# Attention and experts on eight cores: own value buffer, expert tables in front, one group on ScalarE's queue, early pieces regrouped

## The chip, the cores and the metric

The kernel runs on the 8 cores of one Trainium2 chip. Each core takes two of the sixteen sequences and exchanges nothing with the others. The metric is the device time of the slowest core, in microseconds; the figure of a kernel is the median of several runs. Each core has TensorE (matmuls), VectorE, ScalarE and GpSimd, SyncE, which here only issues DMAs, and 16 DMA engines.

## The reference

The input x has 16 sequences of 512 tokens with 128 channels. The layer computes, in float32:

```
xn = layernorm(x)
Q, K, V = xn W^T + b + (xn A^T) B^T / 8        # 16 heads of 8 channels
scores = Q K^T / sqrt(8) + slope[head] * (pos_k - pos_q)
a = softmax(scores) V;  o = a Wo^T + bo + (a Ao^T) Bo^T / 8
x1 = x + xn + rezero * o
yn = layernorm(x1)
p = softmax(yn gate_w + gate_b);  w = p where among the top 2 of 8 experts, else 0
out = x1 + sum over experts e of w[e] * (relu(yn w1[e] + b1[e]) w2[e] + b2[e])
```

## The kernel before, in words

**Groups and steps.** The heads of one sequence form 4 groups of 4 heads; two sequences give 8 groups, numbered 0 to 7. A group has 4 steps, one for each block of 128 queries, so there are 32 steps. Each step has two sides (two heads each); this text counts sides from 0, side = 2 t + 0 or 1 for slot t. In a side TensorE computes two score tiles of 128 x 512 (`score`, line 617) into banks 0 to 3, and VectorE reduces both to row maxima in one instruction (line 947). Six slots later (`LAG`) the transposed scores of the step are computed (`score_t`, line 632) with the negative maximum as an extra row, ScalarE takes the exponential (line 835), and one and a half slots after that they are multiplied with the values (`weigh`, line 650) into the context bank.

**Stacks.** Queries and keys of a group lie as stacks of 128 partitions, `Qst` and `Kst`. Each head has 32 rows: three kinds of parts (high, high and low for one, high, low and high for the other), which together carry float32 precision through the fast format, and a kind of constant and maximum rows. Group 0 is built by VectorE (line 1067). The other groups come from whole projections: TensorE projects Q or K of all heads (`project_whole`, line 606), ScalarE writes it in full and in its high part (`split_hi`, lines 811 and 812), GpSimd the low part (`split_lo`, line 431), and SyncE copies 32 partitions at a time into the stacks (`place_group`, line 365): six DMAs of 64 KB for a group. The index m of a projection runs over K and Q of sequence 0 (0, 1) and of sequence 1 (2, 3). The constant rows come from HBM, are cast by GpSimd (line 464) and placed by SyncE (line 345). The row maxima of a group are turned by TensorE (line 547), negated in full and high part by ScalarE (line 826), GpSimd makes the low part (line 459), and SyncE places both (line 377). The transposed scores of a group wait for these two DMAs.

**Order.** Each engine has a program written out by hand, executed in order, with semaphores between them. SyncE's DMA program before: x of sequence 0, the small weights, x of sequence 1, biases, gate and expert biases; constants of sequence 0; groups 1 and 2; then for each k the two maxima pieces of group k and group k + 4, and after the first maxima also group 3, the constants of sequence 1, and the expert tables `w1` and `w2` (1 MB each, lines 382 and 383). ScalarE's queue issues four loads at the start, the constants last, which waits for x of sequence 0.

**Early pieces.** Between the sides of the first slots TensorE does the preparation that is left (`fill_side`): projection 1 in slot 0, values of sequence 0 in slot 1 (`v_half`, line 522), the transpose of the normalised sequence 1 in slot 2 (line 511), projections 2 and 3 in slots 3 and 4, values of sequence 1 in slot 5. ScalarE copies each out: `copy_v` writes to `full`, the buffer that also holds the projections 0 and 1, so it waits until GpSimd's `split_lo` has read them. GpSimd's order is: constant cast, the Newton steps and the four normalising instructions for sequence 1 (`normalise_x1`, lines 440 to 446), `split_lo` of 0 and 1, values, and so on. `keep_warm` (line 680) issues matmuls whose result nobody reads.

**After the attention** come the gate and the experts: `hidden` (lines 673 to 675), relu (line 895), `expert_out` (line 763), and the weighted sum on VectorE (line 1019). The change leaves them alone.

Of the kernel before, what the change touches and what calls it, by code (L numbers as in the profile page):

```python
# [88 lines left out]
def small_in_slot(t):  # L89

    names = {-1: ["xn0"], 1: ["v0"], 2: ["xn1"], 5: ["v1"], 25: ["ctx0_0"], 26: ["ctx0_1"], 27: ["attn0"],
             29: ["out0"], 35: ["x2_0"], 36: ["gate0"]}.get(t, [])
    if t >= QT and t % QT == 0 and t // QT <= STEPS // QT:
        names = [f"max{t // QT - 1}"] + names
    return names
# [15 lines left out]
V_IN_SLOT = (1, 5)  # L111
WHOLE_IN_SLOT = {0: 1, 3: 2, 4: 3}
# [47 lines left out]
def layer(nc, d, out):  # L160
    with ExitStack() as ctx:
# [39 lines left out]
        nr = sb("nr", [P, 4, B * QT])  # L201
        full = sb("full", [P, 4, S])
# [81 lines left out]
        def v_copy(b):  # L284
            return full[:, b, :]
# [41 lines left out]

        block = ctx.enter_context(nc.Block())
# [3 lines left out]
        def _(sp):  # L332
# [19 lines left out]
            sp.dma_start(b2[:, :], d["b2"]).then_inc(b_in, 16)  # L352
            sp.wait_ge(consts_ready, 1)
            place_consts(0)

            def place_group(k):

                b, g = k // G, k % G
                heads = slice(PART_ROWS * g, PART_ROWS * (g + 1))
                for i, (stack, parts) in enumerate(((Kst[b], (whole_hi, whole_lo, whole_hi)), (Qst[b], (whole_hi, whole_hi, whole_lo)))):  # L360
                    m = 2 * b + i

                    sp.wait_ge(parts_ready[b], i + 1)
                    for n, part in enumerate(parts):
                        sp.dma_start(stack[n:P:KINDS, g, :].bitcast(F32), part[heads, m, :].bitcast(F32))\  # L365
                          .then_inc((k_placed, q_placed)[i][k], 16)

            for k in range(1, G - 1):
                place_group(k)

            for k in range(STEPS // QT):
# [7 lines left out]
                if k == 0:  # L379
                    place_group(G - 1)  # L380
                    place_consts(1)
                    sp.dma_start(w1[:, :, :], d["w1"].rearrange("e c h -> c e h")).then_inc(w1_in, 16)
                    sp.dma_start(w2[:, :, :], d["w2"].rearrange("e (k p) c -> p (e k) c", p=P)).then_inc(w2_in, 16)
                if k + G < GROUPS:
                    place_group(k + G)
# [9 lines left out]
        def _(pool):  # L395
# [38 lines left out]
            def normalise_x1():  # L434
# [9 lines left out]
                link(pool.tensor_scalar(c, mv[:, QT:, 0], -1.0, None, ALU.mult))  # L444
                for q in range(QT):
# [745 lines left out]
```

## Time and profile before

| | us |
|---|---|
| median of 3 runs | 196.36 (195.36 to 197.42) |
| profiled execution | 194.51 |
| its span on the slowest core, core 3 | 192.7 |
| spans of the eight cores | 187.4, 183.7, 183.2, 192.7, 186.6, 183.1, 188.4, 183.4 |
| busy on core 3: TensorE, VectorE, ScalarE, GpSimd | 176.5, 128.2, 106.1, 34.1 |

The span runs from the first to the last instruction of a core. The mean clocks that TensorE was granted on the eight cores, as shares of 2.4 GHz, are 0.914, 0.923, 0.931, 0.875, 0.914, 0.959, 0.916 and 0.933. A busy TensorE is not one at its peak: the same matmuls take longer at a lower clock. In a timeline "x2" means that neighbouring instructions of the same kind are shown merged, the first number is the start, the second the busy time, and the bracket at the end is the idle time before it and what ended that.

### The profile page before, as it was taken

The numbers are of one execution on the slowest core, as the hardware profiler recorded it, in microseconds if no ns is written. First come the engines' busy times: TensorE is split into PE (matmuls) and PEld (weight loads), VectorE is DVE, ScalarE is ACT, GpSimd is POOL, SyncE is SP. The second block draws the span as 40 slices with busy tenths as digits, with TensorE's granted clock in tenths as the row PEclk, the third lists the DMA queues.
The fourth block names the chain that finished last, engine by engine and source line by source line (L and its number), as shares of the span: only waits on it lengthen the run. The fifth ranks groups of instructions, "written<-read, shape, count | busy, mean of one in ns | idle before, by whom it ended". The sixth has DMA issues, their size and how long they took to land.

```text
span 192.7 us, 3403 instructions; the slowest of 8 cores (183.1 to 192.7 us)
## 1 busy us (share of the span) xinstructions
PE 176.5 (92%) x1291; PEld 100.6 (52%) x1291; DVE 128.2 (67%) x288; ACT 106.1 (55%) x201; POOL 34.1 (18%) x49
## 2 busy tenths in 40 slices
PE   7788779898399989998999989999999999999991
PEld 2333435432122334433444433445999999898891
DVE  1867876677166799999998993327629966423442
ACT  0425332766256799999789799822443625452320
POOL 8037932735003900000000000000000000000000
PEclk9999965555555699999999999859999999999999
DMA  3724132769310201100000000000000000100001
GB/s 96 177 55 82 41 108 62 150 160 301 101 44 5 82 3 53 32 7 0 5 3 5 0 7 1 3 0 0 2 3 0 0 3 0 54 0 3 0 2 54
DMA packets 8083, 8.22 MB, mean 43 GB/s; under 512 B 1721, under 2 KB 6017, under 8 KB 7938
## 3 DMA queue, kind: packets, MB, share of 16 engines
q1 hardware_dynamic: 7696, 7.40, 14.8%
q10 hardware_dynamic: 370, 0.60, 1.3%
q8 instruction: 10, 0.16, 0.4%
q14 instruction: 7, 0.06, 0.1%
HBM read 3.67 MB, written 0.52 MB: 22 GB/s over the span
## 4 chain that ended last, share of the span: by engine, by line
PE 65%; SPq 14%; DMA 7%; DVE 4%; POOL 4%; ACT 2%; issue 2%; DVEq 0%; POOLq 0%
PE PS L650 17%; PE PS L763 15%; PE PS L632 14%; SPq L365 11%; PE PS L673 5%; PE PS L675 4%; PE PS L674 4%; DMA probs<-in_consts 4%; PE PS L516 3%; DVE rowmax L947 3%; DMA x_in<-in_x 2%; ACT probs L835 1%; PE PS L511 1%; POOL const_rows L464 1%; SPq L377 1%
## 5 line engine op out<-in xcount | busy, mean ns | idle before, releaser
L947 DVE TENSOR_REDUCE rowmax<-PS 128x2 f32<-128x1024 f32 x64 | 75.3, 1220 | 18.4 <-PE PS L617 18.1
L835 ACT ACTIVATE probs<-PS 128x512 f32<-128x512 f32 x128 | 67.7, 595 | 19.7 <-PE PS L632 18.8
L650 PE MATMUL PS<-probs,V 128*32 128x256 f32 x512 | 47.8, 452 | 1.7 <-ACT full L843 1.7
L632 PE MATMUL PS<-Qst,Kst 32*128 32x512 f32 x128 | 41.8, 575 | 4.6 <-DMA Qst<-nm_lo 3.5
L617 PE MATMUL PS<-Kst,Qst 32*128 32x512 f32 x128 | 37.7, 590 | 1.7 <-DMA Qst<-whole_lo 0.7
L632 PEld LDWEIGHTS PS<-Qst,Kst 32*128 32x128 f32 x128 | 17.5, 210 | 33.3 <-ACT probs L835 14.2
L895 ACT ACTIVATE probs<-PS,b 128x512 f32<-128x512 f32 x28 | 19.2, 688 | 21.3 <-PE PS L675 20.7
L1019 DVE SCALAR_TENSOR_TENSOR x_in<-PS,weight,x_in 128x128 f32<-128x128 f32 x56 | 15.8, 344 | 20.2 <-PE PS L763 20.1
L763 PEld LDWEIGHTS PS<-w,probs 128*128 128x128 f32 x224 | 26.8, 192 | 1.0
L763 PE MATMUL PS<-w,probs 128*128 128x128 f32 x224 | 27.0, 275 | 0.0
L650 PEld LDWEIGHTS PS<-probs,V 128*32 128x32 f32 x512 | 11.0, 116 | 20.8 <-ACT probs L835 11.1
L617 PEld LDWEIGHTS PS<-Kst,Qst 32*128 32x128 f32 x128 | 14.0, 214 | 6.3 <-issue 3.5
L673 PE MATMUL PS<-whole_hi,w_hi 128*128 128x512 f32 x32 | 14.7, 459 | 0.0
L459 POOL TENSOR_TENSOR nm_lo<-nm_whole,nm_hi 16x128 fp32r<-16x128 f32 x8 | 3.6, 446 | 62.3 <-ACT nm_hi L826 62.3
L674 PE MATMUL PS<-whole_lo,w_hi 128*128 128x512 f32 x32 | 13.1, 409 | 0.0
L675 PE MATMUL PS<-whole_hi,w_lo 128*128 128x512 f32 x32 | 13.1, 409 | 0.0
L680 PE MATMUL PS<-warmer 128*128 128x512 bf16 x23 | 7.0, 460 | 1.4 <-DVE warmer L903 1.4
L673 PEld LDWEIGHTS PS<-whole_hi,w_hi 128*128 128x128 f32 x32 | 6.3, 198 | 3.1 <-issue 1.6
L675 PEld LDWEIGHTS PS<-whole_hi,w_lo 128*128 128x128 f32 x32 | 6.3, 197 | 1.6
L976 DVE TENSOR_SCALAR w<-PS,b 128x512 f32<-128x512 f32 x4 | 2.9, 751 | 5.9 <-PE PS L675 5.9
L674 PEld LDWEIGHTS PS<-whole_lo,w_hi 128*128 128x128 f32 x32 | 6.4, 199 | 0.8
L606 PE MATMUL PS<-xnT,WT 128*128 128x256 f32 (+1 forms) x14 | 6.5, 556 | 0.1
(104 smaller groups left out, 144.7 us busy)
## 6 DMA issues: line engine op xcount, KB each, us to landing
w<-in_w SPq DMA_DIRECT2D x1, 1024.0 KB, 10.0
Kst<-whole_hi SPq DMA_DIRECT2D x14, 64.0 KB, 2.1
Qst<-whole_hi SPq DMA_DIRECT2D x14, 64.0 KB, 2.1
x_in<-in_x SPq DMA_DIRECT2D x2, 256.0 KB, 5.1
probs<-in_consts ACTq DMA_DIRECT2D x1, 512.0 KB, 7.8
out<-x_in SPq DMA_DIRECT2D x2, 256.0 KB, 2.3
Kst<-whole_lo SPq DMA_DIRECT2D x7, 64.0 KB, 2.1
Qst<-whole_lo SPq DMA_DIRECT2D x7, 64.0 KB, 2.1
```

What stands on the lines that cost most here:

```text
L365: sp.dma_start(stack[n:P:KINDS, g, :].bitcast(F32), part[heads, m, :].bitcast(F32))\
L617: pe.matmul(PS[:, j, :], Qst[b][rows, g, q * P:(q + 1) * P], Kst[b][rows, g, :], start=True, stop=True)\
L632: pe.matmul(st_bank(J * w + i), Kst[b][rows, g, q * P:(q + 1) * P], Qst[b][rows, g, :], start=True, stop=True).then_inc(st_ready, 1)
L650: last = pe.matmul(ctx_bank[32 * j:32 * j + 32, queries], values[:, at:at + 32], probs[:, w % PROBS_RING, j, queries], start=first, stop=l ...
L673: pe.matmul(bank, w1_hi[:, e, cols], x_hi[b], start=True, stop=False)
L674: pe.matmul(bank, w1_hi[:, e, cols], x_lo[b], start=False, stop=False)
L675: pe.matmul(bank, w1_lo[:, e, cols], x_hi[b], start=False, stop=True).then_inc(hidden_ready, 1)
L763: last = pe.matmul(bank[:, q * C:(q + 1) * C], h(FC * n + c)[:, q * P:(q + 1) * P], w2[:, FC * e + c, :], start=c == 0, stop=c == FC - 1)
L835: act.activation(probs[:, w % PROBS_RING, B_HEADS[i], :], st_bank(n), ACT.Exp)\
L895: act.activation(h(m), hidden_bank(m), ACT.Relu, bias=chunk_bias(m)).then_inc(h_ready, 1)
L947: dve.reduce_max(rowmax[k % 2][:, 2 * p:2 * p + 2, q], PS[:, 2 * p:2 * p + 2, :], AX_X).then_inc(max_taken, 1)
L1019: last = dve.scalar_tensor_tensor(out=acc[b][:, q, :], in0=PS[:, Y_BANK + n % Y_RING, q * C:(q + 1) * C], scalar=weight[b][:, q, e:e + 1], ...
```

## The change

The values get their own buffer (`v_in`), and `copy_v` loses its wait. GpSimd no longer normalises sequence 1: after the Newton steps it computes a shift (-mean times scale), and ScalarE does the four normalising instructions, between the splits of projection 1 and the values. The two expert tables are issued right behind the front loads of SyncE, ahead of the constants. `place_group` becomes a function for any engine; it issues the high parts as soon as they exist and the low part after its own wait; group 2 is issued from ScalarE's queue in slot 2. The early pieces are placed by side instead of by slot: projection 1 on sides 0 and 1, values on 2 and 3, the transpose on 4, projection 2 on 5 and 6, projection 3 on 7 and 8, values of sequence 1 on 9 and 10; on sides 11 to 14 two filler matmuls each. 

```diff
--- before.py
+++ after.py
@@ -88,7 +88,7 @@
 
 def small_in_slot(t):
 
-    names = {-1: ["xn0"], 1: ["v0"], 2: ["xn1"], 5: ["v1"], 25: ["ctx0_0"], 26: ["ctx0_1"], 27: ["attn0"],
+    names = {-1: ["xn0"], 1: ["v0"], 2: ["xn1"], 4: ["v1"], 25: ["ctx0_0"], 26: ["ctx0_1"], 27: ["attn0"],
              29: ["out0"], 35: ["x2_0"], 36: ["gate0"]}.get(t, [])
     if t >= QT and t % QT == 0 and t // QT <= STEPS // QT:
         names = [f"max{t // QT - 1}"] + names
@@ -108,8 +108,10 @@
     return SMALL.index(name)
 
 
-V_IN_SLOT = (1, 5)
-WHOLE_IN_SLOT = {0: 1, 3: 2, 4: 3}
+V_FROM_SIDE = (2, 9)
+XN1_SIDE = 4
+WHOLE_FROM_SIDE = {1: 0, 2: 5, 3: 7}
+WARM_SIDES = {11: 2, 12: 2, 13: 2, 14: 2}
 
 
 def ring_tiles():
@@ -199,6 +201,8 @@
         stats = sb("stats", [P, B * QT, 6])
         mv = sb("mv", [P, B * QT, 2])
         nr = sb("nr", [P, 4, B * QT])
+        shift = sb("shift", [P, QT])
+        v_in = sb("v_in", [P, B, S])
         full = sb("full", [P, 4, S])
         lo_rows_hi = sb("lo_rows_hi", [P, 2, S], F32R)
         Qst = [sb(f"Qst{b}", [P, G, S], F32R) for b in range(B)]
@@ -282,7 +286,7 @@
         stored = sem("stored")
 
         def v_copy(b):
-            return full[:, b, :]
+            return v_in[:, b, :]
 
         def whole_bank(m):
             return PS[:, (CTX_BANK, RING_BANKS[0], RING_BANKS[1], CTX_BANK)[m], :]
@@ -324,6 +328,21 @@
         def st_bank(n):
 
             return PS[:, DRAIN_BANKS[n % J] if in_drain(n) else ring_bank(n), :]
+
+        def place_group(eng, k):
+
+            b, g = k // G, k % G
+            heads = slice(PART_ROWS * g, PART_ROWS * (g + 1))
+            for i, (stack, his, lo) in enumerate(((Kst[b], (0, 2), 1), (Qst[b], (0, 1), 2))):
+                m = 2 * b + i
+
+                eng.wait_ge(hi_ready, m + 1)
+                for n in his:
+                    eng.dma_start(stack[n:P:KINDS, g, :].bitcast(F32), whole_hi[heads, m, :].bitcast(F32))\
+                       .then_inc((k_placed, q_placed)[i][k], 16)
+                eng.wait_ge(parts_ready[b], i + 1)
+                eng.dma_start(stack[lo:P:KINDS, g, :].bitcast(F32), whole_lo[heads, m, :].bitcast(F32))\
+                   .then_inc((k_placed, q_placed)[i][k], 16)
 
         block = ctx.enter_context(nc.Block())
 
@@ -350,23 +369,12 @@
             sp.dma_start(gate_b[:, :], d["gate_b"].broadcast_to([P, E])).then_inc(gate_in, 16)
             sp.dma_start(b1[:, :], d["b1T"]).then_inc(b_in, 16)
             sp.dma_start(b2[:, :], d["b2"]).then_inc(b_in, 16)
+            sp.dma_start(w1[:, :, :], d["w1"].rearrange("e c h -> c e h")).then_inc(w1_in, 16)
+            sp.dma_start(w2[:, :, :], d["w2"].rearrange("e (k p) c -> p (e k) c", p=P)).then_inc(w2_in, 16)
             sp.wait_ge(consts_ready, 1)
             place_consts(0)
 
...
-            for k in range(1, G - 1):
-                place_group(k)
+            place_group(sp, 1)
 
             for k in range(STEPS // QT):
                 b, g, m = k // G, k % G, k % 2
@@ -377,12 +385,10 @@
                     sp.dma_start(Qst[b][row:P:HEAD_ROWS, g, :].bitcast(F32), part[:, :].bitcast(F32))\
                       .then_inc(negmax_placed[m], 16)
                 if k == 0:
-                    place_group(G - 1)
+                    place_group(sp, G - 1)
                     place_consts(1)
-                    sp.dma_start(w1[:, :, :], d["w1"].rearrange("e c h -> c e h")).then_inc(w1_in, 16)
-                    sp.dma_start(w2[:, :, :], d["w2"].rearrange("e (k p) c -> p (e k) c", p=P)).then_inc(w2_in, 16)
                 if k + G < GROUPS:
-                    place_group(k + G)
+                    place_group(sp, k + G)
 
             for b in range(B):
 
@@ -431,7 +437,7 @@
                 pool.tensor_tensor(whole_lo[:, m, :], full[:, m, :], whole_hi[:, m, :].bitcast(F32), ALU.subtract)\
                     .then_inc(parts_ready[m // 2], 1)
 
-            def normalise_x1():
+            def scales_of_x1():
 
                 var, y, a, c = (nr[:, i, QT:] for i in range(4))
                 pool.wait_ge(x1_seed, 2)
@@ -441,10 +447,8 @@
                     link(pool.tensor_tensor(a, a, var, ALU.mult))
                     link(pool.tensor_scalar(a, a, -0.5, 1.5, ALU.mult, ALU.add))
                     link(pool.tensor_tensor(y, y, a, ALU.mult))
-                link(pool.tensor_scalar(c, mv[:, QT:, 0], -1.0, None, ALU.mult))
-                for q in range(QT):
-                    last = pool.tensor_scalar(xn[1][:, q, :], x_in[1][:, q, :], c[:, q:q + 1], y[:, q:q + 1], ALU.add, ALU.mult)
-                last.then_inc(x1_normalised, 1)
+                link(pool.tensor_tensor(c, mv[:, QT:, 0], y, ALU.mult))
+                link(pool.tensor_scalar(shift[:, :], c, -1.0, None, ALU.mult))
 
             def scale_by_rezero():
                 pool.wait_ge(rest_in, 16 * 3)
@@ -462,7 +466,7 @@
             pool.wait_ge(v_clear, 2 * B)
             pool.wait_ge(consts_in, 16)
             pool.tensor_copy(const_rows[:, :], consts).then_inc(consts_ready, 1)
-            normalise_x1()
+            scales_of_x1()
             split_lo(0)
             split_lo(1)
             place_v(0)
@@ -697,18 +701,22 @@
                 project_first(n)
             project_whole(0)
 
-            def fill_side(t, side):
-
-                if t in WHOLE_IN_SLOT:
-                    project_whole(WHOLE_IN_SLOT[t], side)
-                for b, at in enumerate(V_IN_SLOT):
-                    if t == at and side == 0:
+            def fill_side(n):
+
+                for m, first in WHOLE_FROM_SIDE.items():
+                    if n - first in (0, 1):
+                        project_whole(m, n - first)
+                for b, first in enumerate(V_FROM_SIDE):
+                    if n == first:
                         fill(f"v{b}")
                         v_half(b, 0)
-                    if t == at and side == 1:
+                    if n == first + 1:
                         pass_small(f"v{b}")
-                if t == 2 and side == 0:
+                if n == XN1_SIDE:
                     pass_small("xn1")
+                if n in WARM_SIDES:
+                    pe.wait_ge(hi_ready, WHOLE)
+                    keep_warm(WARM_SIDES[n], CTX_BANK)
 
             for t in range(SLOTS):
                 w = t - LAG
@@ -732,8 +740,7 @@
                         weigh(unit // 2, unit % 2)
                     if side == 0 and names and names[0].startswith("max"):
                         pass_small(names.pop(0))
-                    if t < LAG:
-                        fill_side(t, side)
+                    fill_side(2 * t + side)
                     if t == STEPS + LAG and side == 0:
                         hidden(EARLY_IN_SLOT[t])
                 if t >= LAG:
@@ -814,7 +821,6 @@
             def copy_v(b):
                 act.wait_ge(small_filled, small_before(f"v{b}") + 1)
 
-                act.wait_ge(parts_ready[0], b + 1)
                 act.activation(v_copy(b), small_of(f"v{b}"), ACT.Copy).then_inc(small_emptied, 1)
 
             def negate_max(k):
@@ -834,6 +840,13 @@
                     act.wait_ge(probs_used, 2 * (w - PROBS_RING + 1))
                 act.activation(probs[:, w % PROBS_RING, B_HEADS[i], :], st_bank(n), ACT.Exp)\
                    .then_inc(probs_ready, 1)
+
+            def normalise_x1():
+                act.wait_ge(x1_newton, 4 * NEWTON + 2)
+                for q in range(QT):
+                    last = act.activation(xn[1][:, q, :], x_in[1][:, q, :], ACT.Identity, bias=shift[:, q:q + 1],
+                                          scale=nr[:, 1, QT + q:QT + q + 1])
+                last.then_inc(x1_normalised, 1)
 
             def copy_ctx(c):
                 act.wait_ge(probs_used, 2 * 2 * QT * (c + 1))
@@ -868,12 +881,19 @@
                 if b_step:
                     exp_tile(w, 2)
                     exp_tile(w, 3)
-                if t in V_IN_SLOT:
-                    copy_v(V_IN_SLOT.index(t))
+                for side in range(2):
+                    done = 2 * t + side - 1
+                    if done in V_FROM_SIDE:
+                        copy_v(V_FROM_SIDE.index(done))
+                    if 2 * t + side == XN1_SIDE:
+                        copy_small("xn1", xnT[1][:, :])
+                    for m, first in WHOLE_FROM_SIDE.items():
+                        if done == first:
+                            split_hi(m)
+                    if 2 * t + side == 1:
+                        normalise_x1()
                 if t == 2:
-                    copy_small("xn1", xnT[1][:, :])
-                if t in WHOLE_IN_SLOT:
-                    split_hi(WHOLE_IN_SLOT[t])
+                    place_group(act, 2)
                 if t == 38:
                     exp_logits(0)
 
```

## Rows read from the trace of the kernel before

**Rows 1.** The page of core 3: span line, and TensorE's granted clock in 40 slices, in tenths.
```profile
span 192.7 us, 3403 instructions; the slowest of 8 cores (183.1 to 192.7 us)
...
PEclk9999965555555699999999999859999999999999
```

**Rows 2.** The cores view: span and mean granted clock.
```profile
core 5: 183.1 us, clock 0.959
...
die 0 (median of its cores): 185.6 us, clock 0.918
die 1 (median of its cores): 185.0 us, clock 0.925
```

**Rows 3.** Timeline of TensorE, core 3: start, busy, engine, line, what; transposes M0 to M2.
```profile
27.30 0.38 PE L547 MATMUL PS<-ident,rowmax 128*16 128x128 f32 x1
...
42.03 0.38 PE L547 MATMUL PS<-ident,rowmax 128*16 128x128 f32 x1
...
59.83 0.38 PE L547 MATMUL PS<-ident,rowmax 128*16 128x128 f32 x1
```

**Rows 4.** Timeline of TensorE, core 5: transposes M1 to M3.
```profile
38.13 0.38 PE L547 MATMUL PS<-ident,rowmax 128*16 128x128 f32 x1
...
55.32 0.28 PE L547 MATMUL PS<-ident,rowmax 128*16 128x128 f32 x1
...
65.02 0.28 PE L547 MATMUL PS<-ident,rowmax 128*16 128x128 f32 x1
```

**Rows 5.** Timeline of VectorE, core 3: the first five reductions.
```profile
16.87 5.75 DVE L947 TENSOR_REDUCE rowmax<-PS 128x2 f32<-128x1024 f32 x5 [0.49 <-PE PS L617]
```

**Rows 6.** Timeline of SyncE's DMA issues, core 3: start and length of the issue.
```profile
6.15 1.66 SPq L352 DMA_DIRECT2D b<-in_b  x1
...
21.24 0.47 SPq L365 DMA_DIRECT2D Kst<-whole_hi  x1
...
24.24 0.58 SPq L365 DMA_DIRECT2D Qst<-whole_lo  x1
...
35.73 1.11 SPq L382 DMA_DIRECT2D w<-in_w  x1
37.03 1.32 SPq L383 DMA_DIRECT2D w<-in_w  x1
38.40 7.23 SPq L365 DMA_DIRECT2D Kst<-whole_hi  x1
...
49.42 0.56 SPq L377 DMA_DIRECT2D Qst<-nm_lo  x1
```

**Rows 7.** Timeline of TensorE, core 3: the first matmul behind the second maxima.
```profile
51.12 0.79 PE L632 MATMUL PS<-Qst,Kst 32*128 32x512 f32 x2 [3.49 <-DMA Qst<-nm_lo]
```

**Rows 8.** DMA issues, core 3: KB each, and us from issue to landing.
```profile
Kst<-whole_hi SPq DMA_DIRECT2D x14, 64.0 KB, 2.1
...
probs<-in_consts ACTq DMA_DIRECT2D x1, 512.0 KB, 7.8
```

**Rows 9.** Timeline of GpSimd, core 3: constant cast, normalising, low parts.
```profile
12.61 1.88 POOL L464 CAST const_rows<-probs 64x2048 fp32r<-64x2048 f32 x1 [7.72 <-DMA probs<-in_consts]
...
18.25 1.73 POOL L446 TENSOR_SCALAR xn<-x_in,nr 128x128 f32<-128x128 f32 x4
...
19.95 2.49 POOL L431 TENSOR_TENSOR whole_lo<-full,whole_hi 128x512 fp32r<-128x512 f32 x2
```

**Rows 10.** Timeline, core 3: the copy of values 0, side 8, side 12.
```profile
21.31 0.60 ACT L818 ACTIVATE full<-PS 128x512 f32<-128x512 f32 x1 [1.52 <-POOL whole_lo L431]
...
26.58 0.79 PE L617 MATMUL PS<-Kst,Qst 32*128 32x512 f32 x2 [0.75 <-DMA Qst<-whole_lo]
...
34.94 0.88 PE L632 MATMUL PS<-Qst,Kst 32*128 32x512 f32 x2 [0.78 <-ACT full L818]
```

**Rows 11.** The page's groups: the filler matmuls of before.
```profile
L680 PE MATMUL PS<-warmer 128*128 128x512 bf16 x23 | 7.0, 460 | 1.4 <-DVE warmer L903 1.4
```

**Rows 12.** Stretch of core 3 (PE, PEld, DVE, ACT, POOL busy; clock; DMA; GB/s).
```profile
52.00:66.00 14.00, 14.00 (x97) 3.88 (x93) 9.81 (x8) 9.06 (x18) 5.17 (x3) 0.50 0.17 47
```

More of the change, by code:

```diff
@@ L352, in _ @@
             sp.dma_start(b2[:, :], d["b2"]).then_inc(b_in, 16)
+            sp.dma_start(w1[:, :, :], d["w1"].rearrange("e c h -> c e h")).then_inc(w1_in, 16)
+            sp.dma_start(w2[:, :, :], d["w2"].rearrange("e (k p) c -> p (e k) c", p=P)).then_inc(w2_in, 16)
             sp.wait_ge(consts_ready, 1)
             place_consts(0)
[L356 to L366, printed above, removed]
-            for k in range(1, G - 1):
-                place_group(k)
+            place_group(sp, 1)
             for k in range(STEPS // QT):
```

## The prediction

> **What bounds the kernel now.** I read the page first, then the spans of the cores, then the timelines of TensorE, SyncE, GpSimd and ScalarE up to 70 us, and the DMA landings. The metric is the slowest core: core 3 spans 192.7 us, core 5 183.1 us, with the same instructions; core 5 has a mean clock of 0.959, the median cores of the two dies 0.918 and 0.925 [rows 1, 2]. The clock line of the page says where the 9.6 us are: nine slices at half clock between 26 and 66 us and one more near 130 us [rows 1]. To follow this I use the eight small transposes of line 547 as milestones. M0 comes after the first eight half steps ("sides") of scores, M1 after sixteen, and so on. On core 3 they stand at 27.3, 42.0 and 59.8 us [rows 3]; on core 5, which kept its clock longer, M1 to M3 stand at 38.1, 55.3 and 65.0 [rows 4]. So eight sides at full clock and with no stall take 9.7 us (65.02 - 55.32), and from M2 to the end core 5 takes 183.1 - 55.3 = 127.8 us. Core 3 takes 192.7 - 59.8 = 132.9, that is 5.1 more, for its half clock up to 66 us and near 130.
>
> Two losses sit before M2. First, core 3 needs 14.7 us for M0 to M1. One reduction on VectorE takes 1.15 us (5.75 for five [rows 5]), so at full clock these eight sides are bound by little else; at half clock TensorE is the bound. Second, M1 to M2 takes 17.8 us. Here SyncE issues the two expert tables at 35.7 and 37.0, and its next DMA issue lasts 7.23 us [rows 6]. The row maxima of the second group are queued behind that and behind five further pieces; the low half is issued at 49.42, though M1 was done at 42.4. TensorE waits 3.49 us for it, until 51.12 [rows 7]. Core 5, further ahead, loses more: its M1 to M2 is 17.2 us against 9.7.
>
> **The change part by part**, in core 3's times.
>
> *Expert tables first.* They are now issued behind the front loads of SyncE, the last of which ends at 6.15 + 1.66 = 7.8 us [rows 6]. Before, the queue was held from 35.73 to 45.67, 9.9 us [rows 6]; so it is held until about 17.8. The lower bound is no more than the two issues (2.7 us), the upper one all that lies between 35.73 and the low half at 49.42, 13.7 us, so until 21.5. I take 9.9, the row of the same two instructions. The constants are cast at 12.61 to 14.5 [rows 9], and their two placements slip from 14.5 to 17.8; nothing on TensorE needs them before side 8. Gone is the whole wait before M2. What is late next is the second maximum itself: SyncE now places groups 3 and 4 and the second constants (14 issues) after the first maxima, 14 x 0.60 = 8.4 us, the pitch being (24.24 - 21.24) / 5 [rows 6]. From about 30.6 that ends at 39.0, the two maxima pieces go at 39.0 and 39.6 and land near 41.9, where side 20 wants them at about 41.2. I charge 0.7 us. Bounds: 0 if the issues pack closer, 3.5 as in the row of before.
>
> *The load of constants beside the tables.* It lands 7.8 us after 4.67 [rows 8], at 12.5, and the tables begin to be issued at 7.8. No row shows a table beside it. Lower bound 0: it was issued first. Upper bound: from 10 us on it shares the engines equally, so the last 2.5 us become 5, and everything on GpSimd comes 2.5 us later; 1.4 us of it is paid by the next part, and side 8 and the first weights lose about 1 us. I take 0.2, nearer to "issued first", since the small loads issued on SyncE between 4.7 and 6.2 did not stop it.
> The Trainium skill, "DMA: Bandwidth & Descriptors", section "Queues, rings and completion order", says that each DMA engine takes turns between queues that hold work. By that rule the upper bound applies and the sum is 1 us higher; the rows of before can't decide it.
>
> *GpSimd.* The four normalising instructions leave it: 18.25 to 19.95, 1.7 us [rows 9]. One tiny instruction (0.28 us of pitch) comes in. The low halves start 1.4 us earlier, at 18.5. ScalarE takes the four: at some 0.2 us each, 0.9 us, between the split of the second projection and the copy of the values. That copy waited 1.52 us for GpSimd, from 19.8 to 21.3 [rows 10]; with its own buffer the wait is gone. It starts at 20.7 instead of 21.3: 0.6 us gained on the path to the second transpose, and TensorE's gap there shrinks.
>
> *Group 1.* High parts go before the low parts exist. Issues run from 17.8: two constants, two high K, low K at 20.3, two high Q, low Q at 22.1. With 2.1 us to land [rows 8] plus 0.6 for the tail of the tables ahead of it: 24.8. Before, low Q went at 24.24 and side 8 waited 0.75 us for it until 26.58 [rows 6, 10]. Now VectorE sets side 8; M0 moves from 27.3 to 16.87 + 8 x 1.15 + 0.1 = 26.2, a gain of 1.1.
>
> *Group 2 on ScalarE's queue.* Six issues at 0.6 us hold ScalarE for 3.6 us from 23.3 to 26.9. SyncE needs them no more, so the first maxima no longer queue. But on ScalarE the split of projection 2 is queued behind them: 26.9 to 28.2; then the copies of the first maxima to 28.7, then the split of projection 3 to 29.9, then the copy of values 1 to 30.6. GpSimd's low half of the maxima waits for the split of projection 2 too (28.2 to 29.5, then 0.45), is issued at 30.0 and lands at 31.7. So side 12 starts at about 31.8, against 34.94 on core 3 [rows 10]. All pieces before it, moved one side forward, are hidden in this time; their work is unchanged. If ScalarE's issues cost double, side 12 comes 3.6 us later; if nothing, some 1 us earlier.
>
> *Fillers.* Eight matmuls of 460 ns at most [rows 11] in sides 11 to 14. They lie in slots where TensorE has no weighing yet, so they cost nothing at full clock, at most 8 x 0.46 = 3.7 us at half clock, where TensorE is the bound. I take 0 in the full-clock sum.
>
> **The sum at full clock.** Side 12 at 31.8, four sides and the transposes 5.0: M1 at 36.8 (before 42.0). M2 at 36.8 + 9.7 + 0.7 = 47.2 (before 59.8). The end at 47.2 + 127.8 = 175.0. Constants 0.2. Outside the span lie 194.5 - 192.7 = 1.8 us. So 177.0 us. The profiled execution is at 194.5, 1.9 below the median of 196.4; I compare with the median and do not add the difference, since it is of the size of one stretch at half clock.
>
> **The clock.** Each core would have to keep what core 5 kept and the median cores lost [rows 2]. The clock of core 3 fell near 25 us [rows 1], amid the gaps behind the copy of values and before side 8; these shrink, but new ones appear (side 8 to M0, and the wait for ScalarE near 28). That all eight keep it I hold less likely than not. If the slowest falls before side 12 and returns at about 45 us, M0 to M1 takes 14.7 instead of 10.6 (4.1 more), and three of the next eleven microseconds cost 1 more: 5 us, and 182 us in all. **This is my forecast.**
>
> **Rivals.**
> *Full clock on all cores* (chance 0.27): 177 us. For it: fillers and shorter gaps. Against: the clocks of the median cores [rows 2], and that one core of eight is enough.
> *Half clock stays long* (0.18): as on core 3 now, to 66 us, and a dip near 130: 177.0 + 4.1 + 4.6 (M1 to M2: 14.3 for 9.7) + 2.2 + 2.9 = 190.8. For it: from 52 to 66 us TensorE was busy 14.00 of 14.00 us at half clock and did not get it back [rows 12].
> The Trainium skill, "TensorE: Matmul & The Clock Gate", section "Why this matters for your kernels", holds that sustained matmul work brings full clock. By this rule the forecast would be near 178; this row speaks against it, and the measurement decides.
> *The early block is longer* (0.11): SyncE is held to 21.5. Group 1 lands at 28.5, side 8 is 3 us late, TensorE idles and the clock falls: 182 + 3 = 185 us.
> *Slower than before* (0.05): the slowest core stays at half clock deep into the attention. Each milestone then costs 4.6 us more. From 181.1 (177.0 + 4.1) it takes (198.4 - 181.1) / 4.6 = 3.8 milestones, so half clock beyond 95 us. Without the long gap at 48 us this is less likely than before, and nothing shown lasted past 66.
> *The change only moves the block* (0.04): if the early block and the DMAs behind it cost as much at side 8 as the old one did at side 20, 8 us more than my sum plus a lost clock: 190 to 195 us.
> The forecast keeps 0.35.
>
> **The numbers.** Predicted 182 us. The range 175.5 to 191 holds the full-clock case with its small terms and the case of long half clock; outside remain the two last rivals. A difference under 1% is about what this measurement can't tell from none. Under 194.4 us lie all cases but the slower one and the ends of two others: faster 0.91. The slower case gives slower 0.05; what is left of the moved block (0.01) and the far end of long half clock (0.03) give same 0.04.
>
> **What would show it.** Right: no DMA issue of SyncE above 2 us after 20 us; M0 near 26, M1 near 37 at full clock, M2 at 47 to 53; TensorE's wait for the second maxima under 1.5 us; from M2 to the end 128 us. Wrong: side 8 waiting for group 1 beyond 27; ScalarE's six issues above 5 us; the cast of constants after 14; half clock on any core past 60 us. The last would cost most.

## The result, and the profile after

The changed kernel takes 184.42 us (median of 4 runs, 182.72 to 188.02), the kernel before 196.35 in the same session (4 runs): a ratio of 0.936, 95% interval 0.927 to 0.946. The change makes it faster by 12 us. The forecast was 182, with a range of 175.5 to 191. The profiled execution took 185.06, of which 183.2 lie in the span of the slowest core, now core 1. (Every median below is over all runs; a ratio uses only the runs free of a disturbance that slows one die of the chip, and is left out where too few were.)

The page of core 1: span, granted clock in 40 slices, the group of fillers. They answer to [rows 1] and [rows 11].
```profile
span 183.2 us, 3419 instructions; the slowest of 8 cores (177.5 to 183.2 us)
...
PEclk9999555558999999999999999999999999999999
...
L684 PE MATMUL PS<-warmer 128*128 128x512 bf16 x31 | 11.1, 498 | 1.4 <-DVE warmer L923 1.4
```
Five slices at half clock and part of a sixth stand where core 3 had nine and one more near 130 us. The cores view, as [rows 2]:
```profile
core 1: 183.2 us, clock 0.934
...
core 4: 177.5 us, clock 0.986
...
die 0 (median of its cores): 179.7 us, clock 0.951
die 1 (median of its cores): 180.1 us, clock 0.956
```
The median core went from about 185 to about 180 us, the slowest from 192.7 to 183.2.

TensorE of core 1, with the transposes M0, M1 and M2 that answer to [rows 3]:
```profile
18.09 0.67 PE L610 MATMUL PS<-xnT,WT 128*128 128x256 f32 x2 [1.13 <-DVE WT L1094]
...
32.30 0.38 PE L551 MATMUL PS<-ident,rowmax 128*16 128x128 f32 x1
...
45.89 0.28 PE L551 MATMUL PS<-ident,rowmax 128*16 128x128 f32 x1
...
55.13 0.28 PE L551 MATMUL PS<-ident,rowmax 128*16 128x128 f32 x1
```
M0 is 5 us later than on core 3 before (27.3), M1 3.9 later, M2 4.7 earlier. M1 to M2 takes 9.2 us instead of 17.8: the wait of [rows 7] is gone. From M2 to the end it is 128.1 us, as predicted. The granted clock in stretches of core 1 (columns as in [rows 12]):
```profile
19.00:43.00 24.00, 24.00 (x72) 11.09 (x71) 16.02 (x14) 9.83 (x19) 13.65 (x21) 0.50 0.42 103
43.00:60.00 17.00, 17.00 (x180) 6.96 (x176) 16.46 (x15) 16.14 (x34) 6.95 (x7) 1.00 0.19 54
```
The second stretch is what the change won on the slowest core: full clock from 43 us on, where core 3 had half clock up to 66, and no long wait in it.

SyncE of core 1, as [rows 6]: the tables are issued at 9.2 and 10.0, and no issue of 5 to 8 us is left. The longest behind the start is one of two, after the constants of sequence 1.
```profile
9.16 0.68 SPq L372 DMA_DIRECT2D w<-in_w  x1
10.02 1.48 SPq L373 DMA_DIRECT2D w<-in_w  x1
17.88 0.60 SPq L364 DMA_DIRECT2D Qst<-const_rows  x1
...
39.35 2.57 SPq L341 DMA_DIRECT2D Kst<-whole_hi  x2
```
Core 4 is the core that ran at full clock up to 43.0 us (half clock 43.0 to 46.4). Its TensorE, with the waits behind the first and second maxima:
```profile
26.79 0.27 PE L551 MATMUL PS<-ident,rowmax 128*16 128x128 f32 x1 [0.44 <-DVE rowmax L967]
31.02 0.56 PE L636 MATMUL PS<-Qst,Kst 32*128 32x512 f32 x2 [0.42 <-DMA Qst<-nm_lo]
36.65 0.28 PE L551 MATMUL PS<-ident,rowmax 128*16 128x128 f32 x1
42.55 0.50 PE L636 MATMUL PS<-Qst,Kst 32*128 32x512 f32 x2 [2.27 <-DMA Qst<-nm_lo]
49.42 0.28 PE L551 MATMUL PS<-ident,rowmax 128*16 128x128 f32 x1
```
These are the milestones of my sum at full clock: M0 26.2, side 12 at 31.8, M1 36.8, M2 47.2 predicted; 26.8, 31.0, 36.65, 49.4 measured. Its span of 177.5 stands against 175.0.

### The profile page after: what moved, and what is told of

It reads as the page before. It is cut to its first block, busy times and chain, and to the rows that moved or that the text cites. A ratio compares the mean times of both kernels' runs of the same rounds, so it can differ in the third digit from the quotient of the medians.

```text
span 183.2 us, 3419 instructions; the slowest of 8 cores (177.5 to 183.2 us)
## 1 busy us (share of the span) xinstructions
PE 172.3 (94%) x1299; PEld 100.9 (55%) x1299; DVE 129.1 (70%) x288; ACT 107.4 (59%) x205; POOL 32.7 (18%) x46
## 3 DMA queue, kind: packets, MB, share of 16 engines
q1 hardware_dynamic: 7408, 7.00, 15.5%
## 4 chain that ended last, share of the span: by engine, by line
PE 83%; DVE 8%; ACT 3%; DMA 2%; issue 1%; DVEq 0%
PE PS L654 17%; PE PS L636 16%; PE PS L770 16%; PE PS L621 5%; PE PS L677 5%; PE PS L679 4%; PE PS L678 4%; PE PS L610 3%; PE PS L520 3%; DVE rowmax L967 3%; PE PS L526 3%; DMA x_in<-in_x 2%; PE PS L684 2%; PE PS L515 2%; ACT probs L841 2%; PE PS L590 1%
## 5 line engine op out<-in xcount | busy, mean ns | idle before, releaser
L967 DVE TENSOR_REDUCE rowmax<-PS 128x2 f32<-128x1024 f32 x64 | 74.9, 1219 | 10.4 <-PE PS L621 10.2
L654 PE MATMUL PS<-probs,V 128*32 128x256 f32 x512 | 40.7, 391 | 1.7 <-ACT full L856 1.7
L636 PE MATMUL PS<-Qst,Kst 32*128 32x512 f32 x128 | 37.8, 508 | 0.3 <-DVE full L975 0.2
L621 PE MATMUL PS<-Kst,Qst 32*128 32x512 f32 x128 | 35.7, 554 | 0.6 <-DVE Qst L1087 0.6
L636 PEld LDWEIGHTS PS<-Qst,Kst 32*128 32x128 f32 x128 | 16.3, 186 | 25.1 <-issue 14.1
L770 PEld LDWEIGHTS PS<-w,probs 128*128 128x128 f32 x224 | 26.8, 192 | 1.0
L654 PEld LDWEIGHTS PS<-probs,V 128*32 128x32 f32 x512 | 10.3, 108 | 17.6 <-ACT probs L841 13.8
L621 PEld LDWEIGHTS PS<-Kst,Qst 32*128 32x128 f32 x128 | 13.3, 202 | 6.3 <-issue 4.8
L684 PE MATMUL PS<-warmer 128*128 128x512 bf16 x31 | 11.1, 498 | 1.4 <-DVE warmer L923 1.4
L610 PE MATMUL PS<-xnT,WT 128*128 128x256 f32 (+1 forms) x14 | 7.7, 650 | 1.1 <-DVE WT L1094 1.1
L818 ACT ACTIVATE full<-PS,whole_bias 128x512 f32<-128x512 f32 x4 | 2.7, 687 | 7.2 <-PE PS L610 7.2
L684 PEld LDWEIGHTS PS<-warmer 128*128 128x128 bf16 x31 | 3.0, 114 | 6.7 <-issue 4.2
```

The source lines that it names most:

```text
L621: pe.matmul(PS[:, j, :], Qst[b][rows, g, q * P:(q + 1) * P], Kst[b][rows, g, :], start=True, stop=True)\
L636: pe.matmul(st_bank(J * w + i), Kst[b][rows, g, q * P:(q + 1) * P], Qst[b][rows, g, :], start=True, stop=True).then_inc(st_ready, 1)
L654: last = pe.matmul(ctx_bank[32 * j:32 * j + 32, queries], values[:, at:at + 32], probs[:, w % PROBS_RING, j, queries], start=first, stop=l ...
L684: pe.matmul(PS[:, bank, :], warmer[:, 0:P], warmer[:, :], start=True, stop=True)
L770: last = pe.matmul(bank[:, q * C:(q + 1) * C], h(FC * n + c)[:, q * P:(q + 1) * P], w2[:, FC * e + c, :], start=c == 0, stop=c == FC - 1)
L967: dve.reduce_max(rowmax[k % 2][:, 2 * p:2 * p + 2, q], PS[:, 2 * p:2 * p + 2, :], AX_X).then_inc(max_taken, 1)
```

## The experiments

The theory: tables in front take the stall before M2 away, fillers bring the clock back earlier, the gain is what the slowest core keeps of both. The rivals: the gain comes from ScalarE's queue or from the lighter GpSimd; or from fillers alone; or the clock falls by chance and the order hardly matters. The kernel before, run beside the experiments, had medians of 194.2 (e1 to e4), 195.3 (e5 to e8) and 196.0 (e9 to e12), single runs from 190.4 to 200.3. So medians of different groups compare only to about 2 us. The ratios differ by more: the quickest run of the kernel before was 195.4 beside the change and 190.4 to 192.8 beside the experiments, so kernels that take as long as the change (e3, e5, e6) come out at 0.955 to 0.964 and not at 0.936. The gain is therefore best read as 7 to 12 us.

**e1: the tables go back**, all else as changed.
```diff
-            (w1 and w2 behind b2)
                     place_consts(1)
+                    sp.dma_start(w1 ...)
+                    sp.dma_start(w2 ...)
```


> The changed kernel with the two expert tables issued again after the first maxima and the second constants. Theory (the block of SyncE's queue was the largest loss): one DMA issue of 5 to 8 us comes back before the second maxima, TensorE waits 4 to 7 us for them between M1 and M2, and the time is 190 to 194 us. Rival (the gain is the clock, by fillers and order): the block hides, M1 to M2 stays below 11 us and the time is 184 to 187 us.


Measured: 194.75 us, ratio 0.998 (0.984 to 1.012). All of the gain is gone. SyncE and TensorE of core 6, its slowest:
```profile
38.01 7.13 SPq L341 DMA_DIRECT2D Kst<-whole_hi  x2
...
48.38 0.56 SPq L383 DMA_DIRECT2D Qst<-nm_lo  x1
```
```profile
42.12 0.28 PE L551 MATMUL PS<-ident,rowmax 128*16 128x128 f32 x1
50.13 0.79 PE L636 MATMUL PS<-Qst,Kst 32*128 32x512 f32 x2 [4.49 <-DMA Qst<-nm_lo]
58.83 0.38 PE L551 MATMUL PS<-ident,rowmax 128*16 128x128 f32 x1
```
```profile
PEclk9999855589655555999999999999999999999999
```
The clock line is the point: on seven cores the clock came back at 37.5 to 40.6 us, as in the changed kernel, and fell again at 47.7 to 50.8 (the eighth, core 7, first fell at 42.1); on core 6 that is at 49.9, within TensorE's wait for the second maxima from 45.6 to 50.1. What the fillers win, the stall takes.

**e4: the kernel before with the tables in front**, nothing else.
```diff
+            sp.dma_start(w1 ...)
+            sp.dma_start(w2 ...)
             sp.wait_ge(consts_ready, 1)
```


> The kernel before with the two expert tables issued behind the front loads and nothing else changed. Theory: this part alone gives most of the gain, about 8 of 12 us: 187 to 190 us, constants landing 1 to 3 us later, no TensorE wait above 2 us for the second maxima. Rival (without the regrouped pieces and fillers the clock stays low): above 192 us.


Measured: 190.19 us, ratio 0.982 (0.974 to 0.989). About a third of the gain. No wait for the second maxima is left on the slowest core (core 7), but half clock lasts until 47 to 63 us on the eight cores:
```profile
PEclk9999855555555899999999999999999999999999
```

**e12: e4 and the fillers on sides 11 to 14**, nothing else.
```diff
+                    if 11 <= 2 * t + side <= 14:
+                        pe.wait_ge(hi_ready, WHOLE)
+                        keep_warm(2, CTX_BANK)
```


> The kernel before with only two parts of the change: tables in front and two fillers on each of sides 11 to 14. Theory (these two carry the gain, each needing the other): 184.5 to 187 us, half clock ending at 37 to 45 us. Rival (the regrouped pieces carry the part that the tables alone lack): as the tables alone, 189 to 191 us.


Measured: 185.73 us (184.47 to 186.58), ratio 0.968 (0.951 to 0.984). Half clock ends at 38.6 to 46.3 us:
```profile
span 184.8 us, 3418 instructions; the slowest of 8 cores (179.7 to 184.8 us)
...
PEclk9999955555999999999999999999999999999997
```
Tables in front and eight fillers give a time within 1.3 us of the whole change; what all the rest adds is less than these comparisons can tell. The fillers took 4.5 us off the kernel with the tables in front by the medians (190.2 to 185.7), 2.7 by the ratios (0.982 to 0.968 of 194). The intervals of the two ratios overlap, so the size stays open. That there is a gain rests on two things: each run of e12 (184.5 to 186.6) is below each run of e4 (189.5 to 195.3), and the half clock ended later on every core of e4 (47.3 to 62.8) than on any of e12.

**e2: the changed kernel without its fillers.**
```diff
-WARM_SIDES = {11: 2, 12: 2, 13: 2, 14: 2}
+WARM_SIDES = {}
```


> The changed kernel without the fillers of sides 11 to 14. Theory (fillers are a small part): the clock comes back at 41 to 46 us instead of 37 to 43, 1 to 2 us longer, 184.5 to 187 us. Rival (the clock is the gain, and the fillers bring it back): half clock lasts beyond 50 us on some core and the time is above 189 us. If the fillers do nothing: 184 us and the clock returns as early.


Measured: 190.13 us (184.35 to 192.85), no ratio; with this spread the median proves little. The trace says more: half clock ends at 42 to 61 us (one core at 38.9) instead of 37.5 to 42.8 (one core at 46.4), and the slowest core, core 1, needs 188.3 us:
```profile
PEclk9999955555555999999999999999999999999998
```
In this run the median core is at 179.7, the same as with fillers; over the five runs it is at 179.7 to 183.5, with fillers (four runs) at 179.8 to 180.6. So no gain on the typical core is shown; what the fillers cut off are the long tails, and the metric is the tail. Core 1 also had a wait of 4.33 us before the second transpose, behind a cast that began only at 17.5. That wait is not the whole cause of a long half clock: cores 2 and 7 waited 1.6 and 0.8 us there and had half clock until 55.8 and 50.2.

**e3: group 2 back on SyncE's queue.**
```diff
             place_group(sp, 1)
+            place_group(sp, 2)
...
-                if t == 2:
-                    place_group(act, 2)
```


> The changed kernel with group 2 placed by SyncE behind group 1 again; ScalarE issues nothing in slot 2. Theory (the first and second maxima queue behind SyncE's issues, 3.7 us more): side 12 starts no earlier although ScalarE is free, the second maxima come later, 185 to 188 us. Rival (ScalarE's 3.7 us cost as much as SyncE's): within 1 us of 184.4.


Measured: 185.03 us (183.97 to 185.34), ratio 0.955 (0.949 to 0.961). No difference from the change that can be measured, and the same clock line as core 1 of it.

**e5: GpSimd normalises sequence 1 again.**
```diff
+                    last = pool.tensor_scalar(xn[1][:, q, :], x_in[1][:, q, :], c[:, q:q + 1], y[:, q:q + 1], ALU.add, ALU.mult)
...
-                    if 2 * t + side == 1:
-                        normalise_x1()
```


> The changed kernel with the four normalising instructions of sequence 1 back on GpSimd. Theory (the move is small either way: GpSimd's low parts come 1.4 us later, ScalarE's copy of the values comes 1.6 us earlier and the transpose waits for GpSimd instead): within 1.5 us of 184.4. Rival (ScalarE's 1.65 us in front of the value copy open the gap in which the clock falls): TensorE's gap before the second transpose shrinks, fewer cores fall at 19 to 25 us, 182 us or less.


Measured: 184.93 us (184.34 to 187.95), ratio 0.964 (0.944 to 0.985). No difference. Three cores kept full clock until 27 and one until 41; the slowest, core 3, lost it at 18.8.

**e6: the tables issued late**, w1 behind group 4's maxima, w2 behind group 5's.
```diff
+                if k == 4:
+                    sp.dma_start(w1 ...)
+                if k == 5:
+                    sp.dma_start(w2 ...)
```


> The changed kernel with the expert tables issued after the maxima of groups 4 and 5 (near 75 and 85 us), and GpSimd's split of the first table moved behind the low half of maxima 5. Theory (the tables in front delay the constants by 1 to 3 us, and with them GpSimd and the first sides): constants land near 12 us, M0 near 26 to 28 us, the slowest core loses its late start, 181 to 183.5 us. Rival (the constants are covered, TensorE's clock decides): 184 to 186 us. If the block hits the maxima there too, some M to M interval grows from 9.7 to above 12 us and the time is above 186.


Measured: 183.68 us (182.26 to 184.67), ratio 0.958 (0.944 to 0.973). This frees the load of the constants from the tables: it lands 7.6 to 8.9 us after its issue instead of 8.3 to 11.0, and the cast starts at 11.8 to 13.6. (GpSimd's split of the first table moves back with it, from behind maxima 2 to behind maxima 5; so also in e7, e9, e10 and e11.) The time does not move by what can be measured. The slowest core, core 0, now had full clock up to 42 us and lost it from 42.0 to 62.5, at the end of a wait of 2.54 us for the second maxima:
```profile
span 182.7 us, 3419 instructions; the slowest of 8 cores (177.4 to 182.7 us)
...
PEclk9999999996555699999999999999999999999999
```

**e7: e6, and group 4 with the second constants placed only after M1.**
```diff
                 if k == 0:
                     place_group(sp, G - 1)
-                    place_consts(1)
-                if k + G < GROUPS:
+                if k == 1:
+                    place_consts(1)
+                    place_group(sp, G)
+                if 1 <= k < GROUPS - G:
                     place_group(sp, k + G)
```


> As the one with late tables, and the second constants and group 4 placed after the second maxima instead of before them. Theory (the second maxima queue behind 14 issues and the 2.5 us issue behind the constants): the interval M1 to M2 falls from 9.2 to 12.8 us to 9.2 to 9.7 on cores that hold full clock; 1 to 2 us less than with late tables alone only if the slowest core is at full clock there, otherwise no difference.


Measured: 189.19 us (187.41 to 192.97), no ratio. The stall before M2 is gone, and stands before M3. SyncE and TensorE of core 4, its slowest:
```profile
46.05 2.76 SPq L341 DMA_DIRECT2D Kst<-whole_hi  x2
...
56.47 0.56 SPq L383 DMA_DIRECT2D Qst<-nm_lo  x1
```
```profile
42.88 0.28 PE L555 MATMUL PS<-ident,rowmax 128*16 128x128 f32 x1
52.04 0.28 PE L555 MATMUL PS<-ident,rowmax 128*16 128x128 f32 x1
58.22 0.80 PE L640 MATMUL PS<-Qst,Kst 32*128 32x512 f32 x2 [2.57 <-DMA Qst<-nm_lo]
67.07 0.38 PE L555 MATMUL PS<-ident,rowmax 128*16 128x128 f32 x1
```
M1 to M2 takes 9.2 us, M2 to M3 15.0, at half clock from 57.4 to 71.1. Fourteen issues in a row ahead of a small urgent DMA are the trouble, wherever they stand.

**e9: e6, with group k + 3 placed after maxima k**, so six issues stand between two maxima and the constants stay behind M0.
```diff
-                if k + G < GROUPS:
-                    place_group(sp, k + G)
+                if 1 <= k <= GROUPS - G:
+                    place_group(sp, k + G - 1)
```


> Late tables, and each group k + 3 placed behind the maxima of group k, so that SyncE never has more than eight issues between two maxima. Theory (the stall before the maxima moves with the issues queued in front of them): on cores at full clock M1 to M2 and M2 to M3 are both 9.2 to 9.8 us, no TensorE wait above 1 us for maxima, and no fall of the clock near 42 or 52 us; 180 to 183 us, the slowest core being one that fell before side 8. Rival (the clock falls there without the wait): the same falls, 183 to 185 us.


Measured: 184.27 us (183.2 to 187.91), ratio 0.960 (0.944 to 0.977). Core 1 ran at full clock from end to end, with each of M1 to M5 9.2 to 9.8 us behind the one before and no wait above 1 us; the others fell at 22 to 25 us (core 0 also from 11.1 to 14.5):
```profile
core 0: 181.4 us, clock 0.944
core 1: 173.4 us, clock 1.000
```
So this order at full clock takes 173.4, and the others, which fell early, took 5.6 to 8.0 us more.

**e8: seven more fillers, one each on sides 4 to 10** of the changed kernel.
```diff
+                if n in EARLY_WARM:
+                    keep_warm(EARLY_WARM[n], RING_BANKS[0])
```


> The changed kernel with seven more filler matmuls, one on each of sides 4 to 10, into a bank that is free then. Theory (the clock falls near 22 us because TensorE idles between the early pieces, and it costs some 4 us on each core): several cores keep full clock to side 12, which then starts near 32 instead of 36 us; the slowest core 181 to 184 us. Rival (the fillers come after the gaps and cost TensorE time at half clock): the same falls, 185 to 187 us.


Measured: 188.35 us (186.53 to 201.08), no ratio. In the profiled run six cores kept full clock past 42 us, where only one did in the changed kernel. Two of them (cores 0 and 3) kept it to the end; the other four lost it at 42.6 to 44.8, just behind the wait for the second maxima. So on most cores the early fall was gone, as the theory had it. But a core that fell paid for them at half clock (8.6 us for sides 8 to 12 instead of 7.3), and the slowest, which had fallen at 24.3, lost the clock once more from 116.5 to 123.3:
```profile
core 3: 175.9 us, clock 0.995
core 4: 185.5 us, clock 0.934
```

**e10: e9, and GpSimd normalises again**, as in e5. **e11: e10, and three fillers ahead of the second transpose.**
```diff
                 if n == XN1_SIDE:
+                    pe.wait_ge(hi_ready, 2)
+                    keep_warm(3, RING_BANKS[0])
                     pass_small("xn1")
```


> As the one before, with the normalising of sequence 1 back on GpSimd. Theory (with constants near 12.5 us GpSimd is early enough, and the value copy of ScalarE no longer waits 1.65 us): TensorE's gap before the second transpose shrinks below 1 us, fewer cores fall before 25 us, 0 to 2 us less than the one before. Rival (it falls as often): no difference.

> As the one before, with three filler matmuls in the gap before the second transpose. Theory (the early fall follows that gap): most cores reach side 12 near 31 to 33 us at full clock; the slowest core 178 to 182 us. Rival (the fall near 22 us does not follow this gap): the falls stay and the fillers cost up to 1 us on cores at half clock.


Measured: e10 182.69 us (182.12 to 187.97), no ratio; e11 183.27 (179.86 to 189.08), ratio 0.941 (0.916 to 0.966). The gap before the second transpose falls from 0.79 us on core 2 of e9 to 0.26 on core 4 of e10:
```profile
22.18 0.66 PE L517 MATMUL PS<-ident,xn 128*128 128x128 f32 x4 [0.79 <-ACT v_in L826]
```
```profile
20.89 0.66 PE L519 MATMUL PS<-ident,xn 128*128 128x128 f32 x4 [0.26 <-ACT v_in L828]
```
Eight cores of e10 now spread over 8 us. The fastest kept full clock, the slowest fell at 19.5:
```profile
core 4: 173.0 us, clock 0.996
core 5: 178.2 us, clock 0.970
core 6: 180.9 us, clock 0.941
```
In the six runs of e11 the median core stands at 173.7 to 175.1, against 179.8 to 180.6 in the four of the changed kernel, but the slowest core at 178.1 to 187.3. Two runs (180.5 and 179.9 us in all) are under every run of the changed kernel, four are not, and the interval overlaps that of e9. So the typical core gained 6 us, and the metric at most part of it, since a single core decides it. No version is shown to be better than the change.

## Why the prediction came out right, and where its steps missed

**The stall before M2: right.** e1 puts the table block back and gets the wait (4.49 us) and the time (194.75) back. The block in front was to hold SyncE until 17.8. On core 2 the first placement of the constants was issued until 18.3 (15.73 with a length of 2.55), on core 5 until 18.0; on core 4 the queue took it at 14.93 in 0.76 us. On core 1 it went at 17.88 because the cast ended only at 17.85. So 17.8 is the late end of what the cores show, a block of 9.9 us is not among it (2.55 is the longest issue behind the tables), and TensorE didn't wait for it.

**The second maxima: under-sized.** I charged 0.7 us within bounds of 0 to 3.5; core 4 waited 2.27. I counted fourteen issues at 0.60. The first two behind the placing of the second constants take 1.00 and 1.65 us on core 4, as a pair 2.70 instead of 1.15. With the half clock that follows (43.0 to 46.4) M1 to M2 took 12.8 us on core 4 against the 10.4 of the sum, and that is nearly its whole miss of 2.5 us. Of the signs that I had named, no SyncE issue above 2 us after 20 us came out (the longest single one is 1.76 on the eight cores), a wait for the second maxima under 1.5 us did not.

**The constants beside the tables: mis-sized.** I took 0.2 us, "issued first". The load landed 9.1 to 11.0 us after its issue on seven cores and after 8.3 on core 4, where the kernel before shows 6.8 to 8.4 on its eight; the cast began after 14 on three cores, at 15.5 and 16.0 on cores 7 and 1, a sign of a wrong step that I had named. e6 shows the tables to be most of the cause: without them beside it the load takes 7.6 to 8.9. The upper bound of the prediction was the better value.
The Trainium skill, "DMA: Bandwidth & Descriptors", section "Queues, rings and completion order", has each DMA engine go round the queues that hold work; the landing of 11.0 against 7.8 [rows 8] agrees with it, and my choice against it was a step that failed.

A second effect of the late cast was not in my list. On core 1 it ran into VectorE's scaling of the weights:
```profile
15.97 1.88 POOL L468 CAST const_rows<-probs 64x2048 fp32r<-64x2048 f32 x1 [11.08 <-DMA probs<-in_consts]
```
```profile
16.33 1.61 DVE L1094 TENSOR_SCALAR WT<-WT 128x128 f32<-128x128 f32 x1
```
The same instruction takes 0.21 or 0.22 us on the five cores where the cast was over or in its last 0.05 us, and 0.38 and 0.51 on cores 5 and 7, where it began 0.3 and 0.4 us before the cast's end. On core 1 VectorE ended it at 17.94, the cast at 17.85; TensorE waited 1.13 us for it, and the clock of core 1 fell at 18.9, at least 2.4 us before all others. In e3 and e5 three cores cast at 15.2 to 15.5, fell at 18.3 to 18.8 and were the slowest; in e6 no cast came after 13.6 and no clock fell before 22.7. Against a rule: core 7 of the changed kernel cast at 15.5 and fell at 24.8, core 1 of e2 cast at 17.5 and fell at 23.5, and core 4 of e3 cast at 12.4 and fell at 18.6. So the late cast as the cause of the early fall is possible and not shown.
The Trainium skill, "SBUF — State Buffer", section "Who interferes with whom", calls the port pair that VectorE shares with GpSimd an exclusive lock; the 1.61 us agree with it.

**GpSimd and ScalarE: wrong in size, without effect.** The four normalising instructions took 1.65 us on ScalarE, not 0.9. TensorE's gap before the second transpose, which I expected to shrink, was 0.26 to 1.46 us on the eight cores before and is 0.80 to 1.60 on seven of the changed kernel (1.28 on core 2; core 1 has none). e5 puts the instructions back, and no gain or loss can be measured. The buffer of the values does more than I had counted, since the tables in front make GpSimd late. In e12, which has the tables in front but neither of the two, ScalarE's copy waits for the low half again, and TensorE's gap is 1.3 to 5.1 us on seven cores. Core 6 of e12:
```profile
26.38 1.12 PE L511 MATMUL PS<-ident,xn 128*128 128x128 f32 x4 [5.12 <-ACT full L821]
```
The time of e12 shows none of it beyond the 1.3 us, and no run takes the buffer alone away.

**Group 2 on ScalarE's queue: right in its figures** (six issues in 3.7 us, side 12 at 31.0 on core 4 against 31.8) **and worth nothing**: e3 takes it away and stays at 185.0. The sum had side 12 at 31.8 instead of 34.94, a gain of 3.1 us. But 34.94 is core 3 at half clock [rows 10], and 31.8 is a time at full clock. Core 5 of the kernel before kept full clock until 31.6 and was there already:
```profile
31.28 0.74 PE L632 MATMUL PS<-Qst,Kst 32*128 32x512 f32 x2 [0.78 <-ACT full L818]
```
At the same clock the early pieces and group 2 moved side 12 by 0.3 us, from 31.3 to 31.0; the rest of the 3.1 was the clock, counted as a gain of the order.

**The fillers: the step that was mis-sized most.** I costed them at 0 at full clock and at up to 3.7 us at half clock, and let them count only as an argument for the clock. At half clock they do cost: sides 8 to 12 and 12 to 16 together take 1.5 us longer with them than in e2 (7.3 and 6.0 us on core 1 of the changed kernel, 6.6 and 5.2 on core 1 of e2), though core 1 had full clock back within side 14. But they end the half clock of the slowest core sooner, and e12 against e4 prices this at 2.7 to 4.5 us, within the noise said there. My 45 us for the return of the slowest core (42.8 measured) came without a mechanism; the fillers are the likely one.
That TensorE is busy all the time at half clock without getting full clock back [rows 12] was seen again: core 1 was busy 24.00 of 24.00 us up to 43 us. What differs before the return are the full-array fillers of sides 11 to 14: with them half clock ended at 37.5 to 46.4 us on the eight cores (e12: 38.6 to 46.3), without them at 38.9 to 61.1 (e2) and 47.3 to 62.8 (e4).

**The clock of the slowest core: right in its course, wrong in its start.** It fell before side 12 and returned at 42.8; M0 to M1 took 13.6 us, 14.7 predicted. But the fall at 18.9 instead of 25 stretched the sides before M0 too: M0 came at 32.3 instead of 26.2. That is 6.1 us more. M0 to M1 took 1.1 less; M1 to M2, for which the forecast had 10.4 and 1 for the clock, took 9.2, which is 2.1 less; the rest adds 0.1. So the span came out 3.0 us above the forecast's 180.2. 182 was near through errors in both directions, and part of its nearness is luck. Two more signs were missed: M2 of core 1 came at 55.1, outside 47 to 53, and half clock past 60 us, which I had called the costliest, came on core 5, the second slowest (113.8 to 120.7).

## What to carry to other kernels

Compare milestones only at the same clock, or the clock's share is booked as a gain of the order (side 12 above). Where a clock can fall, price a part together with its neighbours: tables in front alone gave 4 us, the other parts with the fillers but without the tables nothing, tables and fillers together 6 us by the ratio and 10 by the medians. Look at the slowest core, not the typical one, since a median core 6 us faster (e11) is not yet a shorter kernel. Before bulk issues are moved, look at what small urgent DMA then stands right behind them on the same queue (e1, e7); in e6, where 8 us lay between a table's issue and the next maxima, nothing was lost.

## What the runs showed of the hardware that was not expected

- The SyncE issue right behind the two 1 MB tables took 5.4 to 7.7 us in the kernel before and 5.5 to 7.6 in e1. In e6, 8 us behind a table, the next one took 0.53. A pair of 64 KB pieces right behind the second constants took 2.54 to 2.83 us in the changed kernel, where such a pair takes 1.15 elsewhere. That bulk still being worked off is the reason is not shown for the pair: in e9 nothing followed the second constants, and on core 1 a pair took 1.91 us at 66.4, 5.6 us after the last piece of the group before.
- A small VectorE instruction took 1.61 us instead of 0.21 while GpSimd's cast ran beside it.
- Single cores lose the clock once more deep in the attention, for 3.4 or 6.8 us: 124.1 to 130.9 before, 113.8 to 120.7 on core 5 after, 116.5 to 123.3 in e8. It stands in the profiled runs of eight of the fourteen kernels, those of before, the change, e4, e5, e8, e10, e11 and e12. From side 24 to the end core 5 of the changed kernel takes 132.1 us, core 1 129.1. What sets it off was not tried.
- Of cores with the same instructions and the same gap of 0.79 us before the second transpose (e9, cores 1 and 2), one kept full clock throughout and the other lost it. What decides this stays open.
